# Moving the sums over context positions from the causal attention to the text product and the quantised attention

**Profile.** How to read it: one execution, slowest core, us unless ns; L and a number is a source line. 1 busy time by engine, 2 the same in 40 slices (tenths; PEclk the granted TensorE clock), 3 DMA queues, 4 the chain that set the end, 5 groups by cost and what they waited for, 6 DMA issues and landing times. The chain is left out here.

```text
span 1488.1 us, 44995 instructions
## 1 busy us (share of the span) xinstructions
PE 1346.6 (90%) x18403; PEld 903.0 (61%) x18458; DVE 1170.7 (79%) x2477; ACT 826.5 (56%) x1338; POOL 571.9 (38%) x649
## 2 busy tenths in 40 slices
PE   3999999999999979997999999975785697999998
PEld 1677777777777743333777777762572264666665
DVE  5788898989888867885788888878697795666564
ACT  1566766676555528773675675545783393433331
POOL 1356566743322129612563563440356423222100
PEclk9999999999999989999999999977997798999999
DMA  6112201111011000000100000000000002334333
GB/s 261 21 20 61 64 18 21 20 20 19 17 20 20 17 1 1 2 1 4 20 17 16 17 16 17 17 1 1 3 4 2 0 2 51 67 75 116 101 74 101
DMA packets 25531, 49.27 MB, mean 33 GB/s; under 512 B 7408, under 2 KB 8432, under 8 KB 24688
## 3 DMA queue, kind: packets, MB, share of 16 engines
q1 hardware_dynamic: 25328, 46.40, 12.9%
HBM read 29.59 MB, written 4.72 MB: 23 GB/s over the span
## 5 line engine op out<-in xcount | busy, mean ns | idle before, releaser
L427 ACT ACTIVATE sb_ring<-banks 128x1024 f32<-128x1024 f32 x192 | 196.5, 1024 | 143.0 <-PE banks L293 139.7
L531 DVE TENSOR_REDUCE sb_ring<-banks 128x16 f32<-128x1024 f32 x192 | 233.7, 1217 | 52.1 <-PE banks L261 30.7
L534 DVE TENSOR_TENSOR sb_ring<-banks,sb_ring 128x1024 f32<-128x1024 f32 x192 | 235.1, 1224 | 6.6
L317 PE MATMUL banks<-sb_ring 128*64 128x18 f32 x6144 | 214.7, 213 | 2.6 <-DVE sb_ring L546 2.6
L317 PEld LDWEIGHTS banks<-sb_ring 128*64 128x64 f32 x6144 | 196.4, 139 | 33.0 <-issue 32.9
L293 PE MATMUL banks<-sb_pack_first,sb_ring 128*128 128x128 f32 x1536 | 208.8, 279 | 4.6 <-ACT sb_ring L421 1.8
L293 PEld LDWEIGHTS banks<-sb_pack_first,sb_ring 128*128 128x128 f32 x1536 | 170.5, 142 | 53.1 <-issue 48.9
L700 POOL TENSOR_SCALAR sb_ring<-sb_x,sb_mean,sb_rstd 128x128 f32<-128x128 f32 x120 | 94.8, 794 | 212.6 <-PE banks L221 212.6
L261 PE MATMUL banks<-sb_G,sb_ring 32*64 32x256 f32 x3072 | 132.7, 401 | 8.9 <-DVE sb_ring L534 5.1
L784 POOL TENSOR_SCALAR sb_G<-sb_G 128x512 bf16<-128x512 f32 (+1 forms) x48 | 92.1, 1918 | 79.1 <-ACT sb_G L498 77.7
L1722 ACT ACTIVATE sb_ring<-banks 128x512 f32<-128x512 f32 x80 | 47.8, 597 | 126.9 <-PE banks L1671 126.9
(11 more groups left out here) (289 smaller groups left out, 2642.2 us busy)
## 6 DMA issues: line engine op xcount, KB each, us to landing
sb_G<-scratch_comb SPq DMA_DIRECT2D x64, 256.0 KB, 5.9
sb_G<-sb_ring SPq DMA_DIRECT2D x736, 16.0 KB
sb_x<-in_x SPq DMA_DIRECT2D x8, 512.0 KB, 7.5
out_x<-sb_x SPq DMA_DIRECT2D x8, 512.0 KB
sb_G<-in_ctxT SPq DMA_DIRECT2D x4, 768.0 KB, 5.4
sb_G<-in_pack_early SPq DMA_DIRECT2D x1, 2688.0 KB, 16.3
sb_pack_rest<-in_pack_rest SPq DMA_DIRECT2D x1, 2399.5 KB, 21.2
scratch_comb<-sb_ring SPq DMA_DIRECT2D x8, 64.0 KB, 1.5
```

Of the source, the lines that this page charges most:

```text
L317: mm = pe.matmul(OB[h, 2 * VW * c:2 * VW * c + 2 * VW], lhsT=pt[:, t % 2, P * c + 64 * b:P * c + 64 * b + 64], rhs=vb[:, g % 2, j, b, c, : ...
L427: act.activation(pt[:, t % 2, :].rearrange("p (g n) -> p g n", g=2), sb["banks"][:, 4:6, :], ACT.Exp).then_inc(s_exp, 1)
L531: dve.tensor_reduce(out=nmx[:, t % 2, :].rearrange("p (g h) -> p g h", g=4), in_=scores, axis=AX.X, op=ALU.max).then_inc(s_max, 1)
L534: dve.tensor_tensor(heads(sx[:, t % 2, :]), scores, nmx[:, t % 2, :].rearrange("p (g h) -> p g h", g=4) .unsqueeze(3).to_broadcast([P, 4, ...
```

**Old kernel.**

- time, median of 3: 1489.35 us (1487.46 to 1493.19)
- profiled execution, its own time: 1489.91 us
- its span: 1488.1 us
- TensorE matmul busy: 1346.6 us, 90%
- VectorE busy: 1170.7 us, 79%
- ScalarE busy: 826.5 us, 56%
- GpSimd busy: 571.9 us, 38%
- granted TensorE clock, mean: 0.96

**Reference program.**

```python
vis = bitnet_linear(dinov2_features, W_d2v, b_d2v)
image_embeds = bitnet_linear(vis, W_img, b_img)
fused = bitnet_linear(text_embeddings, W_txt, b_txt)
for Wa, ba in ((W_att0, b_att0), (W_att1, b_att1)):
    kv = bitnet_linear(image_embeds, Wa, ba)
    k = jnp.concatenate([kv, kv], axis=-1)
    scores = jnp.einsum('bse,bpe->bsp', fused, k) * inv_sqrt_e
    attn = jax.nn.softmax(scores, axis=-1)
    fused = fused + 0.1 * jnp.einsum('bsp,bpe->bse', attn, k)
avg_img = jnp.mean(image_embeds, axis=1, keepdims=True)
concatenated = jnp.concatenate([fused, jnp.broadcast_to(avg_img, (b, s, e))], axis=-1)
h = jax.nn.relu(bitnet_linear(concatenated, W_f1, b_f1))
return bitnet_linear(h, W_f2, b_f2)
```

**Change tried.** The sums leave the causal attention. VectorE takes five of the sixteen after the last clip of `text_product`, nine ahead of the first step of `bit_attention`, and one each at the end of its steps 0 and 3. The multiplication by 1/64 goes from the causal attention to step 8 of `bit_attention`, in front of the maximum of `avg`.

```diff
+AVG_TEXT = 5
@@ attention, VectorE
-            def ctx_average(i):
-                dve.tensor_reduce(out=sb["avg"][:, 8 * i:8 * i + 8], in_=ctx[:, tokens(i)].rearrange("p (b s) -> p b s", s=SEQ),
-                                  axis=AX.X, op=ALU.add).then_inc(s_av, 1)
-                if i == NG - 1:
-                    dve.wait_ge(s_av, NG)
-                    dve.tensor_scalar(sb["avg"][:], sb["avg"][:], 1.0 / SEQ, None, ALU.mult)
...
                 if n in (0, 1):
                     ctx_max(n, i)
-                elif n == 2:
-                    ctx_average(i)
...
+def context_average(dve, sb, i):
+    return dve.tensor_reduce(out=sb["avg"][:, 8 * i:8 * i + 8],
+                             in_=sb["G1"][:, 512 * i:512 * i + 512].rearrange("p (b s) -> p b s", s=SEQ), axis=AX.X, op=ALU.add)
@@ text_product, VectorE, behind its steps
+            for i in range(AVG_TEXT):
+                context_average(dve, sb, i)
@@ bit_attention, VectorE
+            def average(i):
+                context_average(dve, sb, i).then_inc(s_av, 1)
+
+            def average_max():
+                dve.wait_ge(s_av, NG - AVG_TEXT)
+                dve.tensor_scalar(sb["avg"][:], sb["avg"][:], 1.0 / SEQ, None, ALU.mult).then_inc(s_av, 1)
+                dve.wait_ge(s_av, NG - AVG_TEXT + 1)
+                dve.tensor_reduce(out=sb["stat"][:, NG:NG + 1], in_=sb["avg"][:], axis=AX.X, op=ALU.max,
+                                  apply_absolute_value=True)
...
                 elif u == 1:
                     dve.wait_ge(s_const, 2)
-                    dve.tensor_reduce(out=sb["stat"][:, NG:NG + 1], in_=sb["avg"][:], axis=AX.X, op=ALU.max,
-                                      apply_absolute_value=True)
+                    average_max()
...
                     if u is not None:
                         do(u)
+                if s in (0, 3):
+                    average(NG - 2 + s // 3)
...
             ins.then_inc(s_const, 1)
+            for i in range(AVG_TEXT, NG - 2):
+                average(i)
             steps(program)
```

More of the change, by code:

```diff
@@ L142, in attention @@
     s_cr, s_cq, s_cp, s_ce, s_cm = S("c_rounded"), S("c_quantised"), S("c_product"), S("c_moved"), S("c_max")
-    s_cs, s_av = S("c_scaled"), S("c_averaged")
+    s_cs = S("c_scaled")
     s_cone, s_cspread = S("c_row_done"), S("c_spread")
@@ L1232, in bit_attention @@
         "constants", "kT", "kT_ready", "k", "k_ready", "s", "s_max", "s_exp"))
+    s_av = S("averaged")
     s_su, s_rc, s_p, s_pt, s_ptc, s_o, s_u = (S(n) for n in ("s_sum", "s_rec", "p", "pT", "pT_ready", "o", "updated"))
```

**Estimate beforehand.** VectorE was taken to set the causal attention's steps from tile 56 on. From 1489.35 us, 6.1 removed (4.2 beside the tiles, 1.9 at the end) and 1.2 added (0.8 and 0.4) gave 1484.5 us, range 1480.5 to 1488.0.

**After the run.** About level: a run takes 0.46% less time than it did.

| | before | after |
|---|---|---|
| time, median of 7 runs | 1490.17 us (1485.08 to 1493.19) | 1483.25 us (1478.50 to 1484.98) |
| ratio | | 0.9954, 95% interval 0.9936 to 0.9971 |
| span of the profiled execution | 1488.1 us | 1480.3 us |
| VectorE busy | 1170.7 us | 1171.1 us |
| TensorE matmul busy | 1346.6 us | 1342.8 us |

A forecast was written before the change was run, and what follows sets the result against it.

The forecast's parts named there:

- the new places: Text product and quantised attention, where the averages go: together 1.2 us added, most of them falling into waits of VectorE.
- Seven sums beside the tiles 56 to 63, 4.2 us: Late causal attention, paced by VectorE: seven averages lie between the maxima of tiles 56 and 63, 7 x 0.6 us removed.
- the wait for TensorE: Causal steps without an average: VectorE already waits for TensorE, 0.53 us in one, which hides part of the 4.2 us gain.
- the better fed TensorE: Late causal attention: TensorE, better fed without the averages, should fall less often to its lower clock; no size given.
- The end of the causal attention, 1.9 us: Behind tile 63: without the averages GpSimd, at 1007.98, ends last instead of VectorE, at 1009.85; 1.9 us sooner.
- The text product, 0.8 us: End of the text product: five averages last until 1044.5, past ScalarE's end at 1043.7, which adds 0.8 us.
- The quantised attention, 0.4 us: Average of step 3 and the scaling fall where VectorE is nearly full, adding 0.4 us; the other averages fit into waits.
- the way to slower: TensorE's lower clock sets the last causal steps, only 1.9 us won; quantised attention 3 us behind: 1491.3 us, no own chance.

**Why the prediction was right, and where its terms were not.**

The forecast was 1484.5 us, a gain of 4.9 us or 0.3%, and measured were 1483.25 us and a gain of 6.9 us or 0.46% (0.29 to 0.64). It said that VectorE sets the last steps of the causal attention from tile 56 on and that the sums stretch them, that GpSimd would end that block once the sums are gone, that the new places are nearly free, and that the gain is small. This held. What the sums cost in the causal attention, and by what, it had only in part. Its terms:

**Seven sums beside the tiles 56 to 63, 4.2 us.** The first profile gave 4.9 (34.4 to 29.5 us), close, but for another reason than the 7 x 0.6 us of VectorE's time. In a second profile of the unchanged kernel TensorE kept its full clock there (1.00), and the stretch took 31.3 us: VectorE's own time in the steps is worth only 1.8 us. From there to the changed kernel VectorE's busy time in the stretch falls by 3.8 us (29.46 to 25.65), but its idle time rises from 1.8 to 3.9: it waits for TensorE and ScalarE instead. The rest of the gain is the clock: with the sums in place the unchanged kernel took 31.3, 32.9 and 34.4 us at 1.00, 0.95 and 0.90, while each of the three kernels without these sums took 29.5 us at 1.00 in its one profile. The forecast named both effects, the wait for TensorE and the better fed TensorE, and let them cancel without a size for either; that is the step that was mis-sized.

**The end of the causal attention, 1.9 us.** That GpSimd would end last was right (999.7 us against VectorE's 998.2). The stretch from the maxima of tile 63 to the next block fell by 4.4 us, from 21.6 to 17.1. In the second profile of the unchanged kernel it was 19.1, so that 2.0 us are VectorE's, as forecast, and up to 2.5 more the clock's. In the profile that the forecast read, TensorE was at full clock behind the maxima of tile 63 for about 3 us (2 us at 1.00, then 0.71 over 2 us, then 0.50); in the second profile of the same kernel the fall came after about 7 us, and in the changed kernel after between 7 and 8. The third profile of the unchanged kernel, with a fall after 3 us again, took 21.6 us. With four unread matmuls added in each of the late steps the fall came after 16 us, and the stretch took 18.4 us with all sums in it. This part was missing in the forecast.

**The main cause, then.** The kernel is faster because the causal attention, without the sums, is about 7 us shorter from tile 56 to its end; the new places give back about 1. Over both stretches, the unchanged kernel took 50.4, 54.5 and 56.0 us in three profiles, 53.6 in the mean; the changed one takes 46.6. That is 7.0 us, of which 3.8 (50.4 to 46.6) are VectorE's own time and 3.2 in the mean the half-speed stretches of TensorE, which come in some executions with the sums and not in others. This split rests on three profiles and one. That the clock is a cause and not a companion is shown in two ways. In the profiles of the unchanged kernel the same matmuls of tile 62 took 3.65 us at the lower level and 2.11 us at the upper one, behind waits of 1.44 and 1.19 us. And the kernel before with four unread matmuls in each of the late steps, all sums in place and VectorE as busy as before, took 49.9 us in the two stretches at clocks of 1.00 and 0.95, and 0.9977 of the time (0.9962 to 0.9992). With only the first eight sums moved the kernel reached 0.9961 (0.9946 to 0.9976); with only the last eight moved no gain could be measured (1.0005, 0.9984 to 1.0026).

The Trainium skill, in "TensorE: Matmul & The Clock Gate", section "Part 1: The HAM clock gate", says that the array is throttled by default and that activity releases it, and that the number of slow matmuls at a kernel's start differs from run to run with the phase of the gate. These traces agree with the first: with added matmuls the clock behind tile 63 was 0.95, where the unchanged kernel had 0.57 to 0.69. The second speaks of the start; here the same was seen in the middle of a kernel, where three executions of one program had 1.00, 0.95 and 0.90 in the same steps.

**The text product, 0.8 us.** It was 0.75 (26.86 to 27.61), and 26.87 again with the sums left out. In the changed kernel VectorE, with its five sums, ends at 1034.6 us and ScalarE at 1034.1.

**The quantised attention, 0.4 us.** With the sums left out it took 88.91 us with its input scale, with them 89.31: the 0.4 us of the forecast. This agreement shows little, since two kernels with the same eight sums at the front of this block took 88.77 and 89.51 us. The nine at the front do not set its length, as VectorE still waits 1.3 us for TensorE behind them. Against the profile before the stage became 0.45 us shorter all the same (89.76 before), at a mean clock of 0.94 for 0.90.

**What the way to slower had.** It supposed that TensorE's pace at its lower clock would stay and hold the last steps, and that the quantised attention would stay behind by 3 us. TensorE did hold every second step, with waits of 0.4 to 0.9 us, but at full clock (1.00), and the quantised attention was no longer than before (89.31 against 89.76 us).

**The sum.** 7.0 us less 0.75 and 0.4 gives 5.8, inside the measured 4.3 to 9.5. The single profiles before and after differ by 7.8 us, made up of 9.4 in the causal attention, 0.8 ahead of it, 0.6 of cost in the stages between, and 1.8 given back in the rest, where the code is the same. That the forecast of one number came near is in part luck, as two terms were wrong in opposite ways: VectorE's share in the steps was too large by 2.4 us (4.2 for 1.8), and the clock's, 3.2 us in the mean, was left out.

**What to carry to other kernels.**

Where TensorE has just run short of work, an operation on the engine that it waits for costs its duration less the slack of the step, and in addition what TensorE's lower clock takes where the clock falls: look at the granted clock of the stretch, not only at idle times, and at more than one profile, since the same steps may take 31.3 or 34.4 us in two executions. Work that nobody reads for a while goes where its engine already waits, such as beside the unread matmuls at the front of the next stage, and only up to the length of that wait: nine sums of 0.6 us did not lengthen a front of 6 to 7 us, and the five put behind the last clip cost 0.75 us, because they outlasted ScalarE. To price a placement, compare with a kernel that leaves the work out, not with the kernel before, and with several profiles where the price is small: the 0.4 us in the quantised attention are less than the 0.7 us between two profiles with the same work in it.

**What the runs showed of the hardware.**

TensorE's clock fell to its lower level in steps in which its longest wait for VectorE was 1.4 us, where I had looked for such falls only in the emptier end of the block. In the same steps after the change, with waits of 0.2 to 0.7 us, it did not fall. The length of the wait alone does not decide it: in its second profile the unchanged kernel had waits of up to 1.3 us in these steps and kept 1.00. So this differs between executions of one kernel: 1.00, 0.95 and 0.90 over the same seven steps, and 50.4, 54.5 and 56.0 us from tile 56 to the end of the block. It is not the only part that varies. The kernel before spread over 1484.8 to 1494.6 us in 19 runs and the changed one over 1478.5 to 1485.0 in 7, and the part ahead of tile 56, which no edit touches, took 953.1 to 958.6 us in the eight profiles.

In the quantised attention the first product was copied 6.3, 6.4 and 6.3 us after the block's start in three profiles of the kernel before, and 7.0 to 8.0 us in the other five, also where nothing had been added to this block or to the one ahead of it. The granted clock over the front was 0.78 or 0.79 in the three profiles of the kernel before and 0.62 to 0.71 in those five, and the front was the longer the lower the clock. What decides it was not tried.
